# Positions loaded as 1 KB rows and transposed by TensorE, and a reordered start of VectorE's work in a fused attention and expert layer

**Trace summary.** The page is one execution under the profiler, slowest core; times in us unless marked ns, Lnnn a source line. Parts: engine busy times, 40 slices in busy tenths (PEclk is TensorE's granted clock), DMA queues, the critical chain, the costliest instruction groups (busy, mean ns, idle before and its releaser), DMA issues.

```text
span 541.9 us, 21587 instructions
## 1 busy us (share of the span) xinstructions
PE 474.2 (88%) x7695; PEld 366.0 (68%) x7695; DVE 416.7 (77%) x1268; ACT 324.6 (60%) x833; POOL 359.4 (66%) x564
## 2 busy tenths in 40 slices
PE   3676899999999999999999998889999999998830
PEld 1663566676766666676666665578889999987720
DVE  6376689899898989989999998766774555558837
ACT  2373676767767676776767676546555655555420
POOL 4342758888888888888888885427785655464430
PEclk9987999999999999999999999979999999999985
DMA  6920101121122212121111101133744333368938
GB/s 162 260 61 3 33 19 53 39 74 39 61 61 63 78 53 89 40 63 48 57 55 40 57 24 44 57 110 96 213 139 138 126 128 118 116 191 273 326 121 289
DMA packets 53527, 54.48 MB, mean 101 GB/s; under 512 B 10917, under 2 KB 49199, under 8 KB 53424
## 3 DMA queue, kind: packets, MB, share of 16 engines
q1 hardware_dynamic: 46944, 36.28, 23.9%
q0 software_dynamic: 6480, 16.82, 8.4%
HBM read 29.57 MB, written 23.90 MB: 99 GB/s over the span
## 4 chain that ended last, share of the span: by engine, by line
PE 50%; DVE 28%; issue 9%; DMA 6%; SPq 3%; ACT 3%; POOL 1%; POOLq 0%; DVEq 0%; ACTq 0%
DVE negmax L729 12%; PE logit_banks L1497 9%; PE bank L1362 6%; PE logit_banks L1322 5%; PE qkv_banks L1271 5%; PE logit_banks L1516 5%; DVE ropes L714 4%; PE logit_banks L1330 4%; DMA y_in<-result_rows 3%; PE qkv_banks L1282 3%; PE qkv_banks L1262 3%; PE bank L1473 2%; DMA xres<-in_L_ffn_W_dram 2%; DVE rden L736 2%; PE qkv_banks L1312 1%
## 5 line engine op out<-in xcount | busy, mean ns | idle before, releaser
L657 POOL DMA_INDIRECT result_rows<-blocks_io,blk_dest x71 | 70.3, 990 | 65.4 <-ACT blocks_io L1220 30.7
L624 POOL DMA_INDIRECT routed_rows<-xs,slots x64 | 66.0, 1032 | 16.9 <-issue 16.9
L729 DVE TENSOR_REDUCE negmax<-logit_banks 128x16 f32<-128x1024 f32 x64 | 75.0, 1213 | 2.2 <-PE logit_banks L1303 2.2
L1131 ACT ACTIVATE late<-logit_banks 128x1024 f32<-128x1024 f32 x64 | 62.0, 1021 | 15.6 <-PE logit_banks L1330 15.6
L631 POOL TENSOR_TENSOR ropes<-rope_a,ropes 128x512 f32<-128x512 f32 x32 | 41.2, 1286 | 40.0 <-DVE ropes L714 40.0
L1009 DVE TENSOR_TENSOR gated<-xn,logit_banks 128x176 f32<-128x176 f32 x71 | 23.9, 337 | 49.6 <-ACT xn L1225 45.5
L736 DVE RECIPROCAL rden<-bank 128x256 f32<-128x256 f32 x32 | 56.0, 1749 | 2.3 <-PE bank L1355 2.3
L1225 ACT ACTIVATE xn<-logit_banks 128x176 f32<-128x176 f32 x71 | 22.5, 317 | 52.8 <-PE logit_banks L1497 52.8
L1497 PE MATMUL logit_banks<-w_hi,x_hi 128*128 x142 | 47.6, 335 | 7.2 <-DVE x_lo L1020 6.2
L615 POOL TENSOR_TENSOR mid<-mid,mask 128x512 f32<-128x512 f32 x44 | 44.8, 1037 | 13.1 <-ACT mid L1112 13.1
L1497 PE MATMUL logit_banks<-w_lo,x_hi 128*128 x142 | 46.1, 324 | 0.0
(11 more groups left out here) (224 smaller groups left out, 1351.7 us busy)
## 6 DMA issues: line engine op xcount, KB each, us to landing
blocks_io<-routed_rows SPq DMA_DIRECT2D x71, 128.5 KB, 2.3
y_in<-result_rows SPq DMA_DIRECT2D x32, 256.0 KB, 4.1
x_sb<-in_x_dram SPq DMA_DIRECT2D x32, 128.0 KB, 2.1
out_dram<-o_sb SPq DMA_DIRECT2D x16, 256.0 KB, 4.0
ctx_sb<-in_ctx_dram SPq DMA_DIRECT2D x32, 64.0 KB, 2.4
blocks_io<-in_L_ffn_W_dram SPq DMA_DIRECT2D x4, 512.0 KB, 6.6
mid<-mT SPq DMA_DIRECT2D x128, 4.0 KB
routed_rows<-pad_row SPq DMA_DIRECT2D x15, 128.5 KB, 3.3
```

The costliest lines, as they stand in the source:

```text
L624: nc.gpsimd.indirect_dma_start(routed[:, :], bass.IndirectOffsetOnAxis(ap=slots[:, t.slot(TR), k:k + 1], axis=0), xs[:, t.slot(TR), k, :], ...
L657: nc.gpsimd.indirect_dma_start(results[:, :], bass.IndirectOffsetOnAxis(ap=blk_dest[:, b.slot(RB):b.slot(RB) + 1], axis=0), y_sb[:, b.slot ...
L729: V.tensor_reduce(negmax[:, t.par, 16 * half:16 * half + 16], ps_s[:, 1024 * half:1024 * half + 1024].rearrange("p (h k) -> p h k", k=N), ...
L1131: S.activation(pT[:, 1024 * half:1024 * half + 1024], ps_s[:, 1024 * half:1024 * half + 1024], ACT.Exp, scale=SCALE).then_inc(exp_done, 1)
```

**Starting point.**

| what | value |
|---|---|
| median of 3 executions | 546.31 us (545.05 to 548.07) |
| the profiled execution | 543.63 us, its span 541.9 us |
| TensorE (PE) busy | 474.2 us, 88% of the span |
| VectorE (DVE) busy | 416.7 us, 77% |
| GpSimd (POOL) busy | 359.4 us, 66% |
| ScalarE (ACT) busy | 324.6 us, 60% |

**Task.**

```python
x = x + cross_attention(layernorm(x), ctx, pos, pos, Wq, Wkv, Wout, bout)   # 32 heads of 8
x = x + experts(layernorm(x), Wg, W1, W2, W3)                                # 8 experts, top 2, SwiGLU, H = 176

def apply_axial_rope(x, pos):          # on q and on k
    freqs = 10000.0 ** (-arange(half) / half)          # half = 2
    ang = pos[..., :, None] * freqs
    cos, sin = cos(ang)[:, :, None], sin(ang)[:, :, None]
    x1, x2 = xr[..., 0], xr[..., 1]
    return stack([x1 * cos - x2 * sin, x1 * sin + x2 * cos], axis=-1)
```

**Change tried.** The positions are read as 32 rows of 256 numbers, one row for each tile, into 32 partitions. TensorE transposes the row's two interleaved coordinates into a PSUM bank (two transposes), and VectorE reads the angles from there. The load is issued after that of Wg, ahead of Wq. In the fourth body from the start (`is_first(t, 3)`), VectorE does the rope of tile 0 and the first four weight splits ahead of the statistics of the third tile (number 2); the splits 4 to 7 stay behind them. TensorE waits for the angles before it writes weights to the bank that held the positions.

```diff
-    pos_rows = pos.rearrange("b n c -> (b n) c").rearrange("(t p) c -> p t c", p=P)
+    pos_rows = pos.rearrange("b n c -> (b n c)").rearrange("(t r) -> t r", t=T)
-        pos_sb = sb("pos_sb", [P, T, 2])
+            pos_raw = first("pos_raw", [T, 2 * P])
+        pos_in, pos_T = sem("pos_in"), sem("pos_T")
+        ps_pos = banks[3][:, 0:2 * T]
             sp.dma_start(wg_raw[:], Wg).then_inc(wg_in, 16)
+            sp.dma_start(pos_raw[:], pos_rows).then_inc(pos_in, 16)
             sp.dma_start(wq_raw[:], Wq.rearrange("(c p) n -> p c n", p=P)).then_inc(wqk_in, 16)
             sp.dma_start(wkv_raw[:], Wkv).then_inc(wqk_in, 16)
-            sp.dma_start(pos_sb[:], pos_rows).then_inc(pos_in, 16)
             load_tile(Turn(0, 1, TR))
...
-                dve.wait_ge(pos_in, 16)
-                step(V.tensor_copy(ang[:, 0, :, :, 0], pos_sb[:]))
-                step(V.tensor_scalar(ang[:, 0, :, :, 1], pos_sb[:], 10000.0 ** -0.5, None, ALU.mult))
+                dve.wait_ge(pos_T, 1)
+                step(V.tensor_copy(ang[:, 0, :, :, 0], ps_pos.rearrange("p (c t) -> p t c", c=2)))
+                step(V.tensor_scalar(ang[:, 0, :, :, 1], ps_pos.rearrange("p (c t) -> p t c", c=2), 10000.0 ** -0.5,
+                                     None, ALU.mult))
...
                 if is_first(t, 2):
                     split_weights(range(8, 11))
+                if is_first(t, 3):
+                    rope(tile(0))
+                    split_weights(range(0, 4))
                 do(stats_of_x, t.plus(5))
                 do(mean_of_x, t.plus(5))
                 if is_first(t, 5):
                     prepare()
                 if is_first(t, 3):
-                    rope(tile(0))
-                    split_weights(range(0, 8))
+                    split_weights(range(4, 8))
...
+            def transpose_pos():
+                pe.wait_ge(pos_in, 16)
+                for c in range(2):
+                    ins = M.transpose(ps_pos[:, c * T:(c + 1) * T], pos_raw[:].rearrange("t (p c) -> t c p", c=2)[:, c],
+                                      ident[0:T, 0:T])
+                ins.then_inc(pos_T, 1)
...
                 if is_first(t, 4):
+                    transpose_pos()
                     transpose_wg()
...
                 if is_first(t, 3):
+                    pe.wait_ge(rope_tables, 1)
                     transpose_weights(range(0, 2))
```

More of the change, by code:

```diff
@@ L279, in xattn_ffn_kernel @@
         wqk_ready = sem("wqk_ready")
-        pos_in = sem("pos_in")
+        pos_in, pos_T = sem("pos_in"), sem("pos_T")
         w_in = sem("w_in")
```

**After the run.** Faster: a run takes 0.56% less time than it did.

The changed kernel takes 542.67 us (median of 20 executions, 540.31 to 548.9), the kernel before in the same rounds 544.76 us (20 executions, 542.18 to 548.21). The ratio is 0.9944, with a 95% interval of 0.9925 to 0.9963. That is 0.0056 x 544.76 = 3.1 us less, with 2.0 to 4.1 us by the interval. The two medians lie only 2.1 us apart; the ratio is of the fast executions alone, without the slow one of 548.9 us, and its interval holds both figures. The profiled execution of the changed kernel took 541.64 us, its span 539.9 us.

A forecast was written before the change was run, and what follows sets the result against it. The prediction took the kernel to be bound by its loads where the change acts: 546.3 us less 3.1 us for earlier weight loads, with transposes counted as nothing, gave about 543.2 us, range 540.8 to 546.0.

The forecast's parts named there:

- the load bounds the start: At the start, until 19.44 us: TensorE waits for W1 and W2, held back by the 8-byte load of the positions.
- the issue behind the positions: On the loads' queue, tile 1's x: its issue was to fall from 3.46 to about 0.4 us.
- An earlier start: Behind the start, attention runs as an ordered pipeline, so the lead of about 3.1 us should reach the end nearly whole.
- The two transposes, counted as nothing: On TensorE before 10 us, where it is mostly idle: transposes and reads from PSUM were to cost nothing.
- the issue sets the landing: Loads of bout, Wout, W1 and W2: starting about 3.1 us earlier, they were to save 3.1 us of the time.
- contention: Among the loads that crowd together at the start: it could keep a microsecond of the gain.
- the new order frees little: VectorE's rope and first splits ahead of the third tile's input wait of 8.23 us: little gain on the path.
- The way to a slower kernel: Weights land no earlier, third tile's statistics move to 25.87, normalised tile 1.7 us late: 548.0 us; slower by over 0.5%: 0.05.

**Why the prediction was right, and where a step of it missed.**

**The main cause.** The load of the positions went as 4,096 pieces of 8 bytes, and these held the transfer engines, and the queue behind them, just when the start waits for the weights. In the kernel before, the engines were fully busy from 5 to 7 us and moved 43 and 16 GB/s; with rows of 1 KB they moved 333 GB/s in the first of these stretches. In the two profiles TensorE began with the weights at 17.10 us instead of 19.44, and at the first output projection the kernel was 2.67 us ahead. Over 20 executions the gain is 0.56% (0.37 to 0.75%), 3.1 us; the two medians are 2.1 us apart.

**What shows it.** The clearest run is the one with the load of 8-byte pieces issued twice: the kernel took 1.0055 of the time (1.0023 to 1.0088), so one more such load costs about 3.0 us. With the load changed to rows and VectorE's order as before, it took 0.9968 (0.9939 to 0.9998), a gain that the interval only just keeps apart from none. With the order changed and the load as before, it took 0.9989 (0.9956 to 1.0021), no difference that can be measured. With the load, still in 8-byte pieces, moved to its new place it took 1.0008 (0.998 to 1.0035), so the place alone brings nothing that can be seen. Together they show that the shape of the load counts; they don't show that it is the whole gain.

**That the load bounds the start: right.** The prediction had the issue behind the positions fall from 3.46 to about 0.4 us; it fell to 0.43 us, and W1 and W2 were issued 3.13 us earlier (5.37 against 8.50). An earlier start was forecast to reach the end nearly whole: the lead was 2.67 us at the first output projection, 2.57 us 256 us later, and 2.01 us at the end of attention in the two profiles. The two transposes, counted as nothing, ran at 4.88 us for 0.41 us, long before TensorE had weights to work on.

**That the issue sets the landing: the step that missed.** The prediction carried the whole 3.1 us from the issue over to the time, and named contention only as a possible microsecond. In the changed kernel W1 and W2 were issued 3.13 us earlier and landed 2.42 us earlier (16.97 against 19.39), as the last transfer grew from 9.02 to 9.73 us. In three other profiles with an earlier issue less of it arrived. With only the load changed, the weights were again issued 3.13 us earlier, but landed 0.56 us earlier (18.83). Without any load of the positions they were issued 3.51 us earlier and landed 1.24 us earlier. With the 8-byte pieces moved ahead of Wq, they were issued 1.2 us earlier and landed 2.36 us later (21.75). So the landing does not follow the issue microsecond for microsecond, and it scatters by about 2 us.

An early issue is also no gain by itself. With the 8-byte pieces issued on another queue, no issue stood still and W1 and W2 were issued from 5.32 us instead of 8.50, yet the kernel took 1.004 of the time (1.0003 to 1.0077). That doesn't show that the queue's standstill costs nothing, as the positions landed there at about 12.3 us instead of 8.2 and held VectorE back.

The Trainium skill, "DMA: Bandwidth & Descriptors", section "Issuing engines are not separate DMA queues", has loads of different issuers run on the same 16 engines and interleave, with only the issuer's own time saved; the run with the other queue agrees, with 3.2 us of earlier issues and no gain, though the late positions weigh in that too.

**That the total came out is in part luck.** The gain of 3.1 us that was forecast agrees with the 3.1 us by the ratio, but is not shown to be made up as forecast: the traces show 2.3 to 2.7 us of it in the start, with a landing that scatters by as much, and the interval of 2.0 to 4.1 us holds all of these. The forecast time of 543.2 us was counted from 546.3 us, a median of three executions; over 20 that kernel took 544.76 us, from which 3.1 us less is 541.7 us, and 542.67 us was measured. The size of the term also differs by the way it is taken: the second load of 8-byte pieces added 1.95 us to the queue's standstill and moved the issue of the weights by 1.99 us, but TensorE's start by 4.04 us and the time by 3.0 us (1.3 to 4.8).

**That the new order frees little: not contradicted, and not resolved.** From the first weight transpose to the first logits it took 25.11 us before and 24.86 after (41.96 less 17.10), and 24.96 us with the load alone. VectorE's part of the first rope is done early, but VectorE then waits 4.20 us for the first weight. With the order alone that stretch took 24.38 us, 0.73 us less than before, but without any load of the positions it took 24.19 us in the old order, so the stretch varies by that much for other reasons.

**The way to a slower kernel didn't come.** The fear was that the weights land no earlier and the third tile's statistics, now behind the fourth split, make TensorE wait. The weights landed earlier; the statistics moved from 19.81 to 21.72 us, and the normalised tile was ready 2.6 us before TensorE wanted it.

**What stays open.** The parts were timed singly at 0.32% and 0.11%, together 0.43% against 0.56% for the whole; the intervals cover the difference. By the plain medians it is the other way round: 0.85 us for the load alone (544.31 against 545.16 us) and 1.41 us for the order alone (543.75). Both figures lie within both intervals, so how the gain divides between load and order stays open. How much of the load's cost is the engines' time and how much the standstill of the queue wasn't separated either, as the run with the other queue also delayed the positions. And no run shows why the landings of the same loads scatter.

**What to carry to other kernels.**

A small load whose last dimension is cut into single numbers or pairs is to be judged by its pieces and not by its kilobytes: 32 KB in pieces of 8 bytes kept the transfer engines full for about 2 us, in which some 600 KB of rows would have moved (an estimate, at 300 GB/s, from the 333 GB/s that the rows reached). Load it as long rows and transpose on TensorE while that is idle. Moving such a load to another place or another queue brought nothing here (1.0008 and 1.004 of the time). The gain of 0.56% was about as large as the scatter of a single landing, so it takes many executions to see it; and where a wait is taken away from one engine, look for the next one in its place before counting a gain.

**What the runs showed of the hardware that was not expected.**

The same loads, issued at the same times, landed up to 2.0 us apart in two executions (Wout after 4.6 and 6.6 us, and TensorE began with the weights at 17.10 and 18.97 us), so a single profile is too coarse for a difference of a microsecond in this start. With a second load of 8-byte pieces behind the first, the queue stood 2.99 and 2.42 us, not twice 3.46. And the 8-byte pieces on a queue of their own took 9.1 us from issue to landing, against 5.1 us on the shared one; in that time the engines, full from 8 to 12 us, moved 224 to 343 GB/s for the large loads, which were now issued earlier.
